# A gated attention and mixture-of-experts block: the order of TensorE and ScalarE in the front, routing in two parts, two dense experts moved

## The edit

- TensorE: `sum_both`, `turn_rows_of` and `route` of batches 1 and 2 stand further ahead among the dense experts; experts 7, 8 and 9 stand behind the routing products, experts 10 and 11 (`FRONT` and on) behind the loop over slots. ScalarE's order follows.
- The last batch's rows are turned raw, from `x1_sb`; its logits are put right afterwards: `rstd * raw + shift * (ones @ Wr) + br`. ScalarE normalises these rows, off that way.
- The softmax's division is left out ahead of the top three, which are taken from the exponentials; six tiles (`NEAR`) have theirs taken on their own, the last two afterwards. The division is done later, for the mixing weights.
- The one-hot matrix of rows is made in three parts, and the token sum starts with the first.
- The weights' transposes stand in the loop at slot 8; the biases' order in the tail is 1, 2, 3, 0; table loads of ScalarE are called for elsewhere; `keep_warm` counts differ.

```diff
             keep_warm(3, 6)
             turn_masked(0, first_masked)
-            keep_warm(7, 5)
-            turn_normed(0)
+            keep_warm(rows_bank, 14)
+            turn_rows_of(0, z_sb)
             pe.wait_ge(sims_kept, B - 1)
+            pe.wait_ge(router_copied, 1)
             dense_first(0)
             dense_first(1)
-            route(0)
             dense_second(0)
             dense_first(2)
             dense_second(1)
+            pe.wait_ge(first_step, 1)
+            sum_both(1)
             dense_first(3)
             dense_second(2)
             dense_first(4)
             dense_second(3)
-            pe.wait_ge(first_step, 1)
-            sum_both(1)
+            turn_rows_of(1, z_sb)
             dense_first(5)
+            route(0)
+            pe.wait_ge(sum_scaled, 1)
+            sum_both(2)
+            route(1)
             dense_second(4)
             dense_first(6)
             dense_second(5)
-            turn_normed(1)
-            dense_first(7)
-            route(1)
-            dense_second(6)
-            pe.wait_ge(sum_scaled, 1)
-            sum_both(2)
-            dense_first(8)
             pe.wait_ge(sum_scaled, 2)
             turn_masked(B - 1, last_masked)
-            dense_second(7)
-            turn_normed(2)
+            turn_rows_of(2, z_sb)
+            pe.wait_ge(x1_step, 1)
+            pe.wait_ge(zT_copied, B - 1)
+            turn_rows_of(B - 1, x1_sb)
             route(2)
-            turn_normed(3)
-            route(3)
-            dense_first(9)
-            dense_second(8)
+            route_last()
+            dense_first(7)
+            dense_second(6)
 
             pe.wait_ge(chosen_done, 1)
...
-            dense_first(10)
-            dense_second(9)
-            dense_first(11)
+            dense_first(8)
+            dense_second(7)
+            dense_first(9)
 
             pe.wait_ge(places_done, 1)
             for m in range(PAIRS):
+                if m % (PAIRS // PARTS) == 0:
+                    pe.wait_ge(rows_hot, m // (PAIRS // PARTS) + 1)
...
-            dense_second(10)
-            dense_second(11)
+            dense_second(8)
+            dense_second(9)
...
+                if s == TURN_WEIGHTS:
+                    pe.wait_ge(weights_known, 2)
+                    for n in range(2):
+                        last = nc.tensor.transpose(weightT_ps[:, n, :],
+                                                   pair_weight[:, n].rearrange("p b e -> p (b e)"), ident[:])
+                    last.then_inc(weight_turned, 1)
+            dense_first(FRONT)
             second_product(SLOTS - 1, expert_of(SLOTS - 1))
...
-            keep_warm(4, 2)
+            dense_first(FRONT + 1)
+            dense_second(FRONT)
             pe.wait_ge(late_loaded, 16 * 8)
             pe.wait_ge(weightT_copied, 1)
...
-            pe.wait_ge(y_ready, SLOTS)
-            keep_warm(2, 20)
+            dense_second(FRONT + 1)
+            keep_warm(6, 16)
...
             keep_output(1)
+            measure(1)
             hidden(3)
             keep_output(2)
+            normalise(1)
             hidden(4)
             keep_output(3)
-            measure(1)
+            copy_turned(1)
             hidden(5)
+            measure(2)
             keep_output(4)
             hidden(6)
-            normalise(1)
+            normalise(2)
             keep_output(5)
-            copy_turned(1)
+            copy_turned(2)
+            copy_turned(B - 1)
+            act.wait_ge(shifted, 1)
+            nc.scalar.activation(probs[:, 0:NEAR], logits[:, 0:NEAR], ACT.Exp).then_inc(exp_done, 1)
+            normalise(B - 1)
+            act.wait_ge(shifted, 2)
+            nc.scalar.activation(probs[:, NEAR:], logits[:, NEAR:], ACT.Exp).then_inc(exp_done, 1)
             hidden(7)
...
             dve.wait_ge(exp_done, 1)
-            landed(nc.vector.reduce_sum(row_max[:], probs, AX_X))
-            landed(nc.vector.reciprocal(row_max[:], row_max[:]))
-            landed(nc.vector.tensor_mul(probs, probs, row_all))
...
+            early_found = top_three(range(NEAR))
+            early_found.then_inc(early_known, 1)
+
+            dve.wait_ge(router_copied, 1)
+            dve.wait_ge(norm_coefs, B)
+            for half in range(HALVES):
+                off = nc.vector.scalar_tensor_tensor(
+                    out=offsets[:, half, :], in0=router_const[:, 0, :], scalar=shift[:, NEAR + half:NEAR + half + 1],
+                    in1=router_const[:, 1, :], op0=ALU.mult, op1=ALU.add)
+            landed(off)
+            dve.wait_ge(last_logits_done, 1)
...
+            landed(mark_chosen(early, NEAR))
+            dve.wait_ge(exp_done, 2)
+            landed(top_three(range(NEAR, TILES)))
+            mark_chosen(late, HALVES).then_inc(chosen_done, 1)
...
-            dve.wait_ge(dense_step, E)
-            for b in range(B):
+            for b in range(1, B):
                 rows = even_sum_sb[:, b * HALVES:(b + 1) * HALVES, :]
                 dve.wait_ge(bias_done, b + 1)
                 dve.wait_ge(even_loaded[b], 16)
                 nc.vector.tensor_add(rows, rows, bias_ps[b]).then_inc(bias_added, 1)
+                if b == 1:
+                    add_dense(FRONT)
+                    add_dense(FRONT + 1)
+            dve.wait_ge(dense_step, E)
+            dve.wait_ge(even_loaded[0], 16)
+            rows = even_sum_sb[:, 0:HALVES, :]
+            nc.vector.tensor_add(rows, rows, bias_ps[0]).then_inc(bias_added, 1)
+            dve.wait_ge(bias_added, B)
```

More of the change, by code:

```diff
@@ L50 @@
 AHEAD = 4
+FRONT = 10
+TURN_WEIGHTS = 8
+NEAR = TILES - HALVES
+PARTS = 3
 PHI = D // 2
@@ L206, in flamingo_block @@
         rows_bank = 7
[L207 removed]
+        logits_ps = ps[:, 4, 0:NEAR * E]
+        last_raw_ps = ps[:, 3, 0:HALVES * E]
+        router_ps = ps[:, 6, 0:2 * E]
         b1T_ps = ps[:, 4, 0:E * HT]
@@ L217, in flamingo_block @@
         y_ps = [ps[:, 2, 0:D], ps[:, 3, 0:D]]
[L218 to L222, removed]
+        weightT_ps = ps[:, 4, 2 * P:4 * P].rearrange("p (a t) -> p a t", a=2)
+        bias_ps = [ps[:, bank, :].rearrange("p (h d) -> p h d", h=HALVES) for bank in (0, 1, 4, rows_bank)]
+        pool_ps = ps[:, 5, 0:KT * B].rearrange("p (k b) -> p k b", k=KT)
+        phi_h_ps = ps[:, 0, 0:B]
+        phi_ps = ps[:, 1, 0:B]
         ctx_loaded = sem("ctx_loaded")
@@ L278, in flamingo_block @@
         logits_done = sem("logits_done")
+        last_logits_done = sem("last_logits_done")
+        router_done = sem("router_done")
+        router_copied = sem("router_copied")
+        rows_hot = sem("rows_hot")
         route_step = sem("route_step")
@@ L371, in _ @@
             sp.wait_ge(sum_landed[0], 16 * (SLOTS // 2))
-            for b in range(B):
+            for b in (1, 2, 3, 0):
                 load_sum(even_sum_sb, 0, b, even_loaded)
@@ L444, in measured_norm @@
             def measured_norm(tiles):
+                settled(nc.gpsimd.tensor_scalar(var_eps[:, tiles], mv[:, tiles, 1], EPS, None, ALU.add))
                 nc.gpsimd.tensor_scalar(neg_mean[:, tiles], mv[:, tiles, 0], -1.0, None, ALU.mult)
-                settled(nc.gpsimd.tensor_scalar(var_eps[:, tiles], mv[:, tiles, 1], EPS, None, ALU.add))
                 invert_root(tiles)
@@ L562, in _ @@
             nc.tensor.transpose(b1T_ps, b1_rows[:], ident[0:E * HT, 0:E * HT]).then_inc(b1_turned, 1)
+            pe.wait_ge(small_loaded, 16 * 5)
+            pe.wait_ge(g_copied, B)
+            for k in range(KT):
+                nc.tensor.matmul(router_ps[:, 0:E], ones_f[:], wr_sb[:, k, :], start=(k == 0), stop=(k == KT - 1))
+            nc.tensor.matmul(router_ps[:, E:2 * E], ones_f[0:1, :], br_row[:], start=True, stop=True
+                             ).then_inc(router_done, 1)
             def sum_both(b):
@@ L592, in turn_normed @@
                         pe.wait_ge(z_done, r + 1)
-                    else:
-                        pe.wait_ge(last_z_done, half + 1)
                     for k in range(KT):
                         col = half * D + k * P
-                        last = nc.tensor.transpose(ps[:, rows_bank, col:col + P], z_sb[:, r, k * P:(k + 1) * P],
+                        last = nc.tensor.transpose(ps[:, rows_bank, col:col + P], source[:, r, k * P:(k + 1) * P],
                                                    ident[:])
@@ L612, in route, with route_last @@
                         last = nc.tensor.matmul(logits_ps[:, r * E:(r + 1) * E], zT_all[:, r, k, :], wr_sb[:, k, :],
-                                                start=False, stop=(r == TILES - 1 and k == KT - 1))
+                                                start=False, stop=(r == NEAR - 1 and k == KT - 1))
                 last.then_inc(logits_done, 1)
+            def route_last():
+                pe.wait_ge(zT_copied, B)
+                for half in range(HALVES):
+                    for k in range(KT):
```

(110 more changed lines are left out.)

105 lines of the change are left out of this document (49 added, 56 removed).

## The program it belongs to

```python
# stage 1: h = ctx, adj_raw = layernorm(x)
sim = einsum('bhnd,bhmd->bnm', Q, K) / (sqrt(d) * H)
threshold = top_k(sim, 76)[0][:, :, -1:]          # per row
A = sigmoid(sim) * (sim >= threshold)
A = (A + swapaxes(A, -1, -2)) * 0.5
x = x + tanh(g_xattn) * ((1 - gamma) * adj_raw + gamma * A)
# stage 2: z = layernorm(x), 12 experts, 3 per row, hidden size 640
logits = z @ Wr + br;  probs = softmax(logits)
top_vals, top_idx = top_k(probs, 3);  ew = softmax(top_vals)
for e in range(12):
    sel = top_idx == e
    w_e = sum(where(sel, ew, 0)) / max(sel.sum(), 1)
    h = relu(z @ w1[e] + b1[e]) @ w2[e] + b2[e]
    out = out + sel.any(-1)[..., None] * (w_e * h)
phi = sigmoid(relu(out.mean(axis=1) @ Wp1 + bp1) @ Wp2 + bp2)
out = out * (1 - (phi > 0.7) * 0.8)
x = x + tanh(g_ffn) * out
```

## Baseline

| what | value |
|---|---|
| median of 3 runs | 296.39 us (296.03 to 298.42) |
| profiled execution, its own time | 298.5 us |
| span of its profile | 296.5 us |
| TensorE busy | 255.9 us (86%) |
| VectorE busy | 134.2 us (45%) |
| ScalarE busy | 108.7 us (37%) |
| GpSimd busy | 113.2 us (38%) |
| mean granted TensorE clock | 0.899 of full |

### Profiler output for the unedited kernel

One profiled execution on the slowest core, in us unless ns is written; L12 is line 12 of the kernel. 1 busy time (PEld: TensorE's weight loads), 2 busy tenths in 40 slices (PEclk: granted clock), 3 DMA queues, 4 the chain that ended last, 5 costly groups with the idle time before them and its releaser, 6 DMA issues.

```text
span 296.5 us, 5246 instructions
## 1 busy us (share of the span) xinstructions
PE 255.9 (86%) x1632; PEld 226.7 (76%) x1632; DVE 134.2 (45%) x415; ACT 108.7 (37%) x334; POOL 113.2 (38%) x141
## 2 busy tenths in 40 slices
PE   8625299999959499699999999999999999999771
PEld 4301199999948388699999999999999999998360
DVE  0899999995030482413224243242231322311264
ACT  4781223356460412343443424424334243342000
POOL 8340230027150002406465564654645546434200
PEclk9955569999985959899999999999999999999965
DMA  6799999901011000302433434424333243431824
GB/s 177 269 371 370 370 369 369 345 21 35 2 35 35 0 2 1 88 2 37 72 53 56 64 49 69 53 55 71 42 69 55 53 67 47 68 35 18 197 89 141
DMA packets 27368, 32.05 MB, mean 108 GB/s; under 512 B 4194, under 2 KB 23246, under 8 KB 27342
## 3 DMA queue, kind: packets, MB, share of 16 engines
q1 hardware_dynamic: 21197, 23.33, 23.4%
q0 software_dynamic: 6144, 8.39, 18.5%
HBM read 23.33 MB, written 8.39 MB: 107 GB/s over the span
## 4 chain that ended last, share of the span: by engine, by line
PE 55%; POOL 12%; issue 12%; DVE 11%; ACT 5%; DMA 5%; SPq 1%; DVEq 0%; POOLq 0%
PE ps L729 16%; PE ps L742 13%; PE ps L624 11%; PE ps L634 7%; POOL zT_all L420 3%; POOL sum_of_even_slots L512 3%; POOL sum_of_odd_slots L512 3%; DVE work_sb L1039 3%; DVE top L1053 2%; DMA x_sb<-in_x_dram 2%; PE ps L612 2%; PE ps L718 1%; DMA a_sb<-sum_of_even_slots 1%; DMA sum_of_even_slots<-shared,scatter_idx 1%; PE ps L597 1%
## 5 line engine op out<-in xcount | busy, mean ns | idle before, releaser
L729 PEld LDWEIGHTS ps<-shared,slot_w 128*128 128x128 f32 x640 | 77.9, 195 | 4.5 <-ACT shared L947 3.0
L729 PE MATMUL ps<-shared,slot_w 128*128 128x128 f32 x640 | 78.4, 279 | 2.7 <-ACT shared L947 2.7
L742 PE MATMUL ps<-w_sb,shared 128*128 x320 | 74.2, 379 | 0.0
L742 PEld LDWEIGHTS ps<-w_sb,shared 128*128 128x128 f32 x320 | 58.4, 190 | 6.6
L1236 DVE TENSOR_SCALAR shared<-ps,weight 128x256 f32<-128x256 f32 x32 | 15.5, 484 | 95.7 <-PE ps L742 95.7
L954 ACT ACTIVATE shared<-ps,b1T 128x128 f32<-128x128 f32 x160 | 44.8, 371 | 13.3 <-issue 10.9
L420 POOL DMA_INDIRECT zT_all<-normed_rows,gather_idx x32 | 32.0, 999 | 38.2 <-DVE gather_idx L1184 28.7
L512 POOL DMA_INDIRECT sum_of_even_slots<-shared,scatter_idx x16 | 25.4, 1586 | 39.6 <-DVE shared L1236 37.9
L947 ACT COPY shared<-ps 128x256 f32<-128x256 f32 x32 | 11.9, 372 | 77.5 <-PE ps L718 77.5
L624 PE MATMUL ps<-zT_all,w_sb 128*128 128x128 f32 x240 | 35.2, 313 | 0.8 <-ACT zT_all L898 0.8
L512 POOL DMA_INDIRECT sum_of_odd_slots<-shared,scatter_idx x16 | 25.3, 1580 | 27.5 <-DVE shared L1236 27.5
(11 more groups left out here) (183 smaller groups left out, 183.9 us busy)
## 6 DMA issues: line engine op xcount, KB each, us to landing
w_sb<-in_L_ffn_w_dram SPq DMA_DIRECT2D x24, 640.0 KB, 11.3
x_sb<-in_x_dram SPq DMA_DIRECT2D x1, 1024.0 KB, 5.8
sum_of_even_slots<-zeros SPq DMA_DIRECT2D x1, 1024.0 KB, 7.6
sum_of_odd_slots<-zeros SPq DMA_DIRECT2D x1, 1024.0 KB, 9.8
normed_rows<-x_sb SPq DMA_DIRECT2D x8, 128.0 KB, 1.7
out_dram<-x_sb SPq DMA_DIRECT2D x4, 256.0 KB, 2.3
a_sb<-sum_of_even_slots SPq DMA_DIRECT2D x3, 256.0 KB, 4.1
zT_all<-sum_of_odd_slots SPq DMA_DIRECT2D x3, 256.0 KB, 4.7
```

The lines of the kernel that those rows point to most:

```text
L729: last = nc.tensor.matmul(hT_ps[odd][:, c, :], slot_w1[:, odd, k * HID + c * P:k * HID + (c + 1) * P], zT_sb[:, k, :], start=(k == 0), sto ...
L742: last = nc.tensor.matmul(y_ps[s % 2], hT_sb[:, s % 2, c, :], w2_flat[:, bass.ds(e * (HT * D) + c * D, D)], start=(c == 0), stop=(c == HT ...
```

## Timing with the edit

The kernel now needs 7.8% less time.

The changed kernel takes 274.36 us (median of 4 runs, 274.02 to 274.52) against 297.40 us for the kernel before, run beside it: a ratio of 0.9218, 95% interval 0.9153 to 0.9282. Among the kernels of the experiments one run of the old order (312.97 us; the others 285.14 to 287.47) fell into a slow state and is left out of its median.

What follows compares the result with a forecast made beforehand. The prediction took the kernel to be bound, where the change acts, by an order and not an engine: first slot 25 us earlier, 5 us charged against it, -25 + 5 = -20, giving 276.5 us, range 270 to 284.

Steps and rivals of the forecast that it cites:

- The point that bounded it: VectorE's wait of 11.10 us for the last batch's turned half, which TensorE puts behind two earlier batches and eight dense experts.
- The times in the front: Before the slot loop: sum turned about 73 us, raw logits 78.5, experts chosen 83, token sum ended 91.5, first slot 98.
- 5.8 us again: Behind the choice of experts, VectorE needs the same 5.8 us as before, so the token sum ends at about 91.5.
- the 15 that the forecast allows: Between choice and first slot: experts chosen at about 83 us, first slot's start at about 98.
- the 21 us: In the front: the experts chosen 21 us earlier, at about 83, with six of eight tiles' top three by then.
- The charge of 5 us behind the front: Near the end: 4 us for experts 10 and 11, plus 1 us for lower clock and new waits.
- The way in which it could have been slower: ScalarE holds relus behind measuring, front gains only 4 us, two experts at half clock in tail: about 301 us; slower: 0.03.

## Review

### Why the prediction was right

**The main cause.** The front of this kernel ends when TensorE has got through its in-order queue, and the change made that queue shorter by 24.6 us (87.01 to 62.41): 9.15 us of waits gone, 8.78 us of two dense experts moved behind the loop, and 6.67 us of work that runs faster, mostly for a clock that stays up. The waits came from order, TensorE's and ScalarE's: 4.72 us were a wait for the choice of experts, which stood behind a late exponential, and 1.51 a table load of ScalarE ahead of the first slot.

With the old order put back alone the changed kernel took 286.0 us (11.7 more than 274.4), with the two experts back in the front 281.0 (6.7 more), with the old routing of the last batch 279.7 (5.3 more). That these sum to 23.7, near the 23.0 gained, is chance: old order and old routing put back together cost 11.7 and not 17.0. Where other parts are missing a part is worth less, since another bound stays in place: the new order in the kernel before gave about 9 us (288.5), of which ScalarE's exponential ahead of a relu gives 8.6 by itself (289.4), and in the changed kernel with the old order the new routing gave nothing (286.0 with and without).

**The point that bounded it: right, but not the only one.** The prediction said that the front was bound by an order and not by an engine, with VectorE waiting 11.10 us for the last batch's turned half. After, the wait is 2.01. But with the new order put alone into the kernel before this wait fell to 3.31 as well, and the kernel was no faster, beyond the spread of its runs, than with the exponential moved ahead of the relu alone (288.5 and 289.4): TensorE, with all twelve experts in the front, was then the bound. The order pays its 11.7 us only with the rest of the change in place; that the experts' move is what frees it there is argued from TensorE's queue and was not shown alone.

**The times in the front: right, partly by luck.** Forecast and measured: the last sum turned at 73 and 72.5, the raw logits at 78.5 and 76.4, the experts chosen at 83 and 81.0, the end of the token sum at 91.5 and 91.4, the first slot at 98 and 97.6. The token sum was forecast from VectorE, "5.8 us again" behind the choice; 83 and 5.8 make 88.8, and the sum itself takes 1.3, so 1.4 us of the 91.5 have no source. In fact VectorE had the first one-hots done at 87.4 and the last at 89.1, and TensorE came to the sum at 90.1, out of expert 9's first product. Two bounds lay 1 to 3 us apart; that the figure held is luck. From the sum's end to the first slot the forecast took 6.5 us where the kernel before has 7.7, without a reason; it was 6.2, because the table load had left that stretch. When the choice was made early without relieving TensorE (the new order alone in the kernel before, 86.9 us), the first slot came 27.9 us behind it and not the 15 that the forecast allows.

**The cause of the early choice: one part was missed.** The forecast gave the 21 us to the order of batches and to the early top three. It didn't see that before the exponential stood behind expert 9's relu on ScalarE and made VectorE wait 6.31 us; the change puts it ahead. In the kernel before, that alone brought the choice from 104.15 to 96.18 us and the time down by 8.6.

**The charge of 5 us behind the front: too high.** The prediction charged 4 us for experts 10 and 11 near the end and 1 us for clock and waits. The late experts cost 2.23 us for the last slot and 0.58 at the end. Against it the loop is otherwise 0.97 us shorter; its first product takes 2.50 us where it took 4.13, behind a shorter wait. Loop and tail together cost 1.84 us and not 5. With a front 0.84 us better than forecast the spans differ by 24.0 us where 20 were forecast; the medians of the runs differ by 23.0, since the profiled execution of the kernel before took 1.0 us more than its median.

**The way in which it could have been slower: not borne out.** It was that ScalarE's relus, held behind the measuring, leave the front a gain of only 4 us, and that the two experts run at half clock in the tail. TensorE idles 2.32 us in the whole front, so the relus held it back hardly at all; and the two experts ran in the tail at 2.23 and 2.16 us, at a granted clock of 1.00.

**Left open.** The one-hots in parts, the place of the table load, the first tile's earlier statistics, the longer run of products that keeps TensorE busy ahead of the first rows, and the late division were not taken apart. The first two experts took 6.33 us with 14 of those products and 7.34 with 5 before, but 6.97 with 14 in one kernel and 6.14 and 6.47 with 5 in two others, so no gain can be read from that.

### What to carry to other kernels

Where engines run in program order, list what each queue holds ahead of the product that decides the next stage; a 0.28 us exponential and its table load, behind a relu that waits for another engine, cost some 8.6 us here. Sum the deciding engine's busy and idle time over the stage: an earlier decision pays only as far as that sum falls, and filler work moved out of the stage pays in full only once the waits that it filled are gone. A part taken out of the finished change and the same part taken out where another is missing gave very different sizes (for the new routing 5.3 us under the new order and 0 under the old); both are needed before a part is called worth something.

### What the runs showed of the hardware

A wait of TensorE cost more than its length here. In the kernel before, expert 10's 20 first products took 4.46 us at a granted clock of 0.50 (1.2 GHz) behind a wait of 4.72 us for the choice; expert 11's took 2.23 at 1.00 (2.4 GHz). With the exponential put ahead of the relu in that kernel the wait was gone, and expert 10's ran from 97.96 to 100.28 at 1.00. The Trainium skill, page "TensorE: Matmul & The Clock Gate", section "What's actually happening", says that the throttled state is the default and activity releases it; these two rows agree. Ahead of the first slot it was the same: behind a wait of 2.32 us its product took 4.01 to 4.13 us in three kernels, behind 0.80 to 0.81 it took 2.50 in five.

The clock also fell without a long wait. In the changed kernel TensorE was recorded busy 1.28 of 2.10 us and then 2.35 of 2.35 us with transposes and products of 12 columns, both at 1.00, and yet expert 7's products behind them took 3.96 us at 0.57.

A table load of ScalarE took 1.28 us, and the exponential started 0.01 us behind it. The Trainium skill, page "ScalarE: Activation LUTs", section "What ACT_TABLE_LOAD costs", gives about 1283 ns for the load, which agrees, and about 1380 ns more for a drain; no such time is seen here, where the relu before ended at 98.77 and the load ran from 98.79 to 100.07.
